# From attention to the experts: order of gathers, casts and ring loads, a threshold search through powers of two, and silu through ln and exp

## What was changed

Four parts. (1) The pool's queue: chunks 0 and 1 are loaded at the projection's start, six casts are spread over the projection's tiles, chunks 3 and 4 follow its last matmul and chunk 2 the logits; the first two gathers come next, and the last six casts after them. 35 chunks instead of 34 are cast ahead. (2) The first two tiles of x are asked for when the last head's queries and keys are done. (3) The search begins with one pass of 16 counts at halving thresholds, and 12 rounds instead of 20 follow. (4) The router's silu is taken on ACT as exp(-ln(1 + exp(-x))) instead of an add and a reciprocal on DVE.

```diff
-ITERS = 20
+GEO, ITERS = 16, 12
...
-    steps = np.array([[k * 4.0 ** -(i + 1) for k in (1, 2, 3)] for i in range(ITERS)], dtype=np.float32)
+    steps = np.array([2.0 ** -(k + 1) for k in range(GEO)]
+                     + [k * 4.0 ** -(i + 1) for i in range(ITERS) for k in (1, 2, 3)], dtype=np.float32)
...
-    NCAST = 34
+    NCAST = 35
...
             g.wait_ge(av_t, 8 * n + 1)
-            u = 12 * h + (o + min(o, 4) if h < H - 1 else o)
+            u = 12 * h + (o + min(o, 4) if h < H - 1 else o + min(o, 1))
             cast_matrix(g, u)
-            if o < 4 and h < H - 1:
+            if o < (4 if h < H - 1 else 1):
                 g.wait_ge(av_t, 8 * n + 5)
                 cast_matrix(g, u + 1)
...
+    def residual_sync(y):
+
+        y.wait_ge(qk_t, 16 * H)
+        load_xr(y, 0)
+        load_xr(y, 1)
...
                 v.wait_ge(sg_s, q + 1)
-                v.tensor_scalar_add(s_sig[1][:], s_sig[0][:], 1.0)
-                v.drain()
-                v.reciprocal(s_sig[1][:], s_sig[1][:])
-                v.drain()
                 v.tensor_mul(s_t1s[:, q * 512:(q + 1) * 512], pr1[:], s_sig[1][:]).then_inc(t1_v, 1)
...
-                s.activation(s_sig[0][:], pr1[:], AF.Exp, scale=-1.0).then_inc(sg_s, 1)
+
+                s.activation(s_sig[0][:], pr1[:], AF.Exp, scale=-1.0)
+                s.drain()
+                s.activation(s_sig[0][:], s_sig[0][:], AF.Ln, bias=1.0)
+                s.drain()
+                s.activation(s_sig[1][:], s_sig[0][:], AF.Exp, scale=-1.0).then_inc(sg_s, 1)
...
+        junk = (s_m256, s_gt, s_eq, s_gts, s_eqs, s_sm)
+        v.tensor_scalar(s_geo[:], s_steps[:, 0:GEO], top, None, ALU.mult)
+        v.drain()
+        for k in range(GEO):
+            if k % 6 == 0 and k:
+                v.drain()
+            ins = v.tensor_scalar(junk[k % 6][:], s_probs[:], s_geo[:, k:k + 1], None, ALU.is_gt, ALU.add,
+                                  accum_out=s_cntb[:, k:k + 1])
+        ins.then_inc(cnt_v, 1)
+        v.wait_ge(cnt_t, 1)
+        v.scalar_tensor_tensor(s_geov[:], pcnt[0][:, 0:GEO], 255.5, s_geo[:], ALU.is_ge, ALU.mult)
+        v.drain()
+        v.reduce_max(lo, s_geov[:], AX.X)
+        v.drain()
+        v.tensor_max(m, lo, s_geo[:, GEO - 1:GEO])
+        v.drain()
+        v.tensor_scalar(s_step[:], s_steps[:, GEO:GEO + 3 * ITERS], m, None, ALU.mult)
+        v.scalar_tensor_tensor(lo, s_geo[:, GEO - 1:GEO], -(2.0 ** -26), lo, ALU.mult, ALU.add)
         for it in range(ITERS):
...
     def ffn_pool(g):
+
+
+        load_chunk(g, 0)
+        load_chunk(g, 1)
+        for k in range(6):
+            g.wait_ge(x2_v, 2 * k + 2)
+            cast_matrix(g, 12 * H - 3 + k)
+        g.wait_ge(proj_t, 2 * NT)
+        load_chunk(g, 3)
+        load_chunk(g, 4)
         g.wait_ge(lg_t, 1)
+        load_chunk(g, 2)
         for i in range(3):
             g.wait_ge(x2_out[i], 16 * ((NT - i + 2) // 3))
             g.wait_ge(x2n_out[i], 16 * ((NT - i + 2) // 3))
-        for c in range(1, RING):
-            load_chunk(g, c)
-        for u in range(12 * H, 3 * NCAST):
-            cast_matrix(g, u)
         gather(g, 0)
         gather(g, 1)
+        for u in range(12 * H + 3, 3 * NCAST):
+            cast_matrix(g, u)
...
     def pool_program(g):
         attn_pool(g)
         stage_end(g, 1)
-        load_chunk(g, 0)
-        for k in range(4):
-            g.wait_ge(x2_v, 4 * k + 1)
-            cast_matrix(g, 12 * (H - 1) + 8 + k)
         ffn_pool(g)
```

More of the change, by code:

```diff
@@ L45, in host_constants @@
         "c_list": listrow.reshape(128, 1280).astype(bfdt),
-        "c_steps": np.broadcast_to(steps.reshape(1, -1), (128, 3 * ITERS)).copy(),
+        "c_steps": np.broadcast_to(steps, (128, GEO + 3 * ITERS)).copy(),
     }
@@ L70, in build_program @@
     low16 = dram_in("c_low16", (128, 128))
-    listrow = dram_in("c_list", (128, 1280), BF16); steps = dram_in("c_steps", (128, 3 * ITERS))
+    listrow = dram_in("c_list", (128, 1280), BF16); steps = dram_in("c_steps", (128, GEO + 3 * ITERS))
     out_t = nc.dram_tensor("out", [T, D], F32, kind="ExternalOutput")
@@ L93, in build_program @@
     s_list = sb("s_list", [128, 1280], BF16)
-    s_steps = sb("s_steps", [128, 3 * ITERS], F32)
+    s_steps = sb("s_steps", [128, GEO + 3 * ITERS], F32)
     s_rsbc = sb("s_rsbc", [128, 256], F32)
@@ L175, in build_program @@
     s_step = sb("s_step", [128, 3 * ITERS], F32)
-    s_cntb = sb("s_cntb", [128, 4], BF16)
+    s_geo = sb("s_geo", [128, GEO], F32)
+    s_geov = sb("s_geov", [128, GEO], F32)
+    s_cntb = sb("s_cntb", [128, GEO], BF16)
     s_tk = sb("s_tk", [128, 32], F32)
@@ L771, in attn_pool, with load_xr @@
             g.wait_ge(av_t, 8 * n + 1)
-            u = 12 * h + (o + min(o, 4) if h < H - 1 else o)
+            u = 12 * h + (o + min(o, 4) if h < H - 1 else o + min(o, 1))
             cast_matrix(g, u)
-            if o < 4 and h < H - 1:
+            if o < (4 if h < H - 1 else 1):
                 g.wait_ge(av_t, 8 * n + 5)
                 cast_matrix(g, u + 1)
+    def load_xr(y, n):
+        y.dma_start(s_xr[n % 2][:], xre[n]).then_inc(xr_in[n % 2], 16)
+    def residual_sync(y):
+        y.wait_ge(qk_t, 16 * H)
+        load_xr(y, 0)
+        load_xr(y, 1)
     def proj_sync(y):
[L781 to L785, removed]
         for s in range(NT):
@@ L789, in proj_sync @@
             if s + 2 < NT:
-                load_xr(s + 2)
+                load_xr(y, s + 2)
             y.wait_ge(x2n_s, s + 1)
@@ L905, in select_tensor @@
         t.matmul(pcnt[1][:, 0:1], s_sum16[:], s_tk[:, 2:3], start=True, stop=True).then_inc(mx_t, 1)
-        for it in range(ITERS):
+        t.wait_ge(cnt_v, 1)
+        t.matmul(pcnt[0][:, 0:GEO], s_sum16b[:], s_cntb[:, 0:GEO], start=True, stop=True).then_inc(cnt_t, 1)
+        for it in range(1, ITERS + 1):
             t.wait_ge(cnt_v, it + 1)
@@ L946, in select_vector @@
         v.drain()
-        v.tensor_scalar(s_step[:], s_steps[:], top, None, ALU.mult)
-        v.tensor_scalar_mul(lo, top, -(4.0 ** -ITERS))
+        junk = (s_m256, s_gt, s_eq, s_gts, s_eqs, s_sm)
[16 more added lines that the diff above has]
+        v.scalar_tensor_tensor(lo, s_geo[:, GEO - 1:GEO], -(2.0 ** -26), lo, ALU.mult, ALU.add)
         for it in range(ITERS):
@@ L954, in select_vector @@
             for k in range(3):
-                ins = v.tensor_scalar((s_m256, s_gt, s_eq)[k][:], s_probs[:], col(16 + k), None, ALU.is_gt, ALU.add,
+                ins = v.tensor_scalar(junk[k][:], s_probs[:], col(16 + k), None, ALU.is_gt, ALU.add,
                                       accum_out=s_cntb[:, k:k + 1])
             ins.then_inc(cnt_v, 1)
-            v.wait_ge(cnt_t, it + 1)
-            v.tensor_scalar(s_tk[:, 20:23], pcnt[it % 2][:, 0:3], 255.5, None, ALU.is_ge, ALU.add, accum_out=m)
+            v.wait_ge(cnt_t, it + 2)
+            v.tensor_scalar(s_tk[:, 20:23], pcnt[(it + 1) % 2][:, 0:3], 255.5, None, ALU.is_ge, ALU.add, accum_out=m)
             v.drain()
@@ L1312, in sync_program @@
         head_sync(y)
+        residual_sync(y)
         stage_end(y, 1)
```

## What the kernel has to compute

```python
x = x + _layernorm(attn(_layernorm(x)))                     # 8 heads, d_head 128, D = 1024
x = x + _layernorm(ffn(_layernorm(x)))
# ffn, per sequence:
logits = silu(h @ router_w1) @ router_w2                    # 1024 -> 128 -> 16 experts
probs = softmax(logits.T, axis=-1)                          # over the 2048 tokens
w, idx = top_k(probs, 256); w = w / (w.sum(-1) + 1e-9)
g = silu(h[idx] @ w1) * (h[idx] @ w2)                       # 1024 -> 2048, per expert
out = zeros.at[idx].add((g @ w3) * w)                       # 2048 -> 1024
```

## The kernel as it stood

| | before |
|---|---|
| median of 3 runs | 2558.46 us (2556.09 to 2565.27) |
| profiled execution: time, span | 2558.54 us, 2557.0 us |
| busy: PE, DVE, ACT, POOL | 78%, 38%, 32%, 8% |
| q0, the pool's DMA queue | 243.55 MB, 61.9% of 16 engines' span |
| q1, the sync and scalar DMA queues | 169.88 MB, 20.2% of 16 engines' span |
| HBM | 586.34 MB read, 153.09 MB written |

### Profiler output for the unedited kernel

The page is one execution under the profiler, slowest core; times in us unless marked ns, Lnnn a source line. Parts: engine busy times, 40 slices in busy tenths (PEclk is TensorE's granted clock), DMA queues, the critical chain, the costliest instruction groups (busy, mean ns, idle before and its releaser), DMA issues.

```text
span 2557.0 us, 41488 instructions; the slowest of 8 cores (2527.3 to 2557.0 us)
## 1 busy us (share of the span) xinstructions
PE 1997.5 (78%) x15169; PEld 1445.3 (57%) x15328; DVE 981.1 (38%) x2482; ACT 827.8 (32%) x1099; POOL 208.4 (8%) x294
## 2 busy tenths in 40 slices
PE   3699999999999999988874119967786886877860
PEld 2367777777777777776432017745564664555540
DVE  3544454544454545533455703212221221222116
ACT  4245555555555455565443001100000000000005
POOL 0000000000000000000001001111111111111000
PEclk8899999999999999999987559989997898998995
DMA  6578796859485767595844987999999999999997
GB/s 163 165 95 104 92 108 100 108 100 115 93 116 99 109 102 112 77 133 103 196 146 110 161 124 166 237 235 234 229 217 230 228 233 225 235 224 230 232 258 274
DMA packets 65496, 416.81 MB, mean 163 GB/s; under 512 B 10162, under 2 KB 10708, under 8 KB 37460
## 3 DMA queue, kind: packets, MB, share of 16 engines
q0 software_dynamic: 30816, 243.55, 61.9%
q1 hardware_dynamic: 33120, 169.88, 20.2%
q10 hardware_dynamic: 1364, 0.70, 0.1%
HBM read 586.34 MB, written 153.09 MB: 289 GB/s over the span
## 4 chain that ended last, share of the span: by engine, by line
PE 57%; DMA 18%; another core or an unknown queue 9%; DVE 6%; issue 4%; ACT 2%; DVEq 2%; ACTq 1%; POOL 1%; POOLq 0%; SPq 0%
PE pA L617 18%; DMA s_w1c<-w 13%; PE pS L537 8%; PE pF L571 7%; PE pY L1158 5%; PE pG L1143 5%; PE pV L1143 4%; PE pF L583 4%; DMA s_w2c<-w 2%; DVEq L341 2%; PE pF L425 1%; DMA s_wv<-wv 1%; DVE s_oh L1083 1%; DMA s_xr<-x 1%
## 5 line engine op out<-in xcount | busy, mean ns | idle before, releaser
L725 ACT ACTIVATE s_et<-pS,s_bias 128x1024 bf16<-128x1024 f32 x512 | 569.6, 1113 | 479.6 <-PE pS L537 477.8
L617 PE MATMUL pA<-s_v,s_et 128*128 128x257 bf16 x4096 | 549.0, 274 | 18.6 <-DVE s_oc L642 8.0
L617 PEld LDWEIGHTS pA<-s_v,s_et 128*128 128x128 bf16 x4096 | 389.5, 98 | 134.9 <-issue 61.8
L1143 PE MATMUL pG<-s_xgT,s_w1c 128*128 128x256 bf16 x2048 | 258.7, 290 | 129.8 <-DMA s_w1c<-w 128.2
L1195 ACT ACTIVATE s_gs<-pG 128x512 bf16<-128x512 f32 x128 | 76.4, 597 | 863.7 <-PE pG L1143 862.5
L537 PE MATMUL pS<-s_qt,s_kt 128*128 128x256 bf16 x2048 | 309.4, 274 | 2.0 <-issue 1.5
L1143 PEld LDWEIGHTS pG<-s_xgT,s_w1c 128*128 128x128 bf16 x2048 | 211.3, 104 | 169.7 <-issue 134.3
L1227 DVE TENSOR_TENSOR s_hb<-pV,s_gs 128x512 bf16<-128x512 f32 x128 | 88.4, 691 | 475.6 <-PE pV L1143 473.8
L1158 PE MATMUL pY<-s_w3c,s_hb 128*128 128x512 bf16 x960 | 232.9, 398 | 37.3 <-DMA s_w3c<-w 34.3
L1143 PE MATMUL pV<-s_xgT,s_w2c 128*128 128x256 bf16 x2048 | 237.3, 275 | 20.8 <-DMA s_w2c<-w 20.7
L1143 PEld LDWEIGHTS pV<-s_xgT,s_w2c 128*128 128x128 bf16 x2048 | 201.2, 99 | 62.0 <-issue 27.0
(11 more groups left out here) (204 smaller groups left out, 1636.5 us busy)
## 6 DMA issues: line engine op xcount, KB each, us to landing
sc_w<-w POOLq DMA_DIRECT2D x102, 1024.0 KB, 12.0
s_w1c<-sc_w SPq DMA_DIRECT2D x34, 1024.0 KB, 17.9
s_w2c<-sc_w SPq DMA_DIRECT2D x34, 1024.0 KB, 25.8
s_w3c<-sc_w SPq DMA_DIRECT2D x34, 1024.0 KB, 34.0
s_w1c<-w POOLq DMA_DIRECT2D x30, 1024.0 KB, 46.7
s_w2c<-w POOLq DMA_DIRECT2D x30, 1024.0 KB, 55.6
s_w3c<-w POOLq DMA_DIRECT2D x30, 1024.0 KB, 65.0
s_xstage<-x SPq DMA_DIRECT2D x16, 512.0 KB, 5.0
```

The source lines that it names most:

```text
L617: ins = t.matmul(pA[qt][:, 0:257], s_et[q % 4][:, i * 256 + qt * 128: i * 256 + qt * 128 + 128], s_v[h % 2][:, kt * 257:(kt + 1) * 257], s ...
L725: s.activation(s_et[q % 4][:], pS[q % 2][:], AF.Exp, bias=s_bias[:, h % 2:h % 2 + 1], scale=SCALING).then_inc(exp_s, 1)
L1143: ins = t.matmul(banks[f // 2][:, (f % 2) * 256:(f % 2 + 1) * 256], wc[c % RING][:, f * 1024 + j * 128: f * 1024 + j * 128 + 128], xgT[:, ...
```

## Forecast, written ahead of the run

Bound by a serial chain from last projection tile to first expert, then by full DMA engines. First expert about 62 us sooner, less 19 for casts, plus 10 for a cast chunk: about 50 us net, 2,510 us, range 2,485 to 2,542.

## Measured

Faster: a run takes 1.2% less time than it did.

The kernel after took 2,532.35 us (median of 4 runs) against 2,561.69 us for the kernel before beside it (also 4): a ratio of 0.9883, 95% interval 0.9854 to 0.9912, so about 29 us less. The time lies in the range given.

What follows compares the result with a forecast made beforehand.

Steps and rivals of the forecast that it cites:

- First term: Logits to first expert: gather's 37 us wait removed, search 20 us shorter less about 10 for the new pass; 47 us.
- The gather's wait: Before the first expert: indices ready at 1469.9 wait until 1507.0 behind the pool queue; gathers put ahead remove 37 us.
- Second term: Projection: about 10 us from the silu's reciprocals and adds, 5 from asking sooner for x tiles; 15 us of gain.
- The silu's 10 us: Projection chain: four reciprocals of 3.35 us, with the add before, less two short activations, save about 10 us in all.
- The other 5 us: Projection start: first residual tiles' wait cost the vector engine 12 us; 5 counted as gain, since chunks and casts share engines.
- Third term: Expert stage: six casts behind the gather cost 39 us, idle DMA takes perhaps 20, one more cast chunk saves about 10.
- The way to end slower: Projection: x tiles land after 23.65 us, each tile takes 12 instead of 8; 60 us, about 2,572 us; slower 0.04.
- the likeliest case: Whole kernel: net gain about 50 us, time 2,510 us; faster given a chance of 0.89.

## Review

### Why the forecast time held, and why terms of it did not

**The main cause.** From the end of attention on, the DMA engines stand idle for 54 us instead of 100 (projection, selection and the first experts, medians of 8 cores), while their work grew by some 15: together about the 29 us gained. With the weight loads put back behind the logits and the last casts back ahead of the gathers, on another chip, idle is 69 us, and the kernel still took 0.992 of the time before (0.988 to 0.9965), some 20 us less. So 31 us of the idle went without these two moves: the projection is 12 us shorter there (179.8 to 167.5 us, of which the silu's rows explain 10) and holds six casts instead of four. No run takes those parts out singly.

The two moves took the other 15 us of idle. What they are worth in time is not settled: 10 us by the ratios, whose intervals overlap (0.988, 0.985 to 0.991, with the moves), 23 by the stages of runs on two chips. They do what was forecast of them, that gathers put first would not stand behind casts and that weights asked for early would be there in time: the first expert no longer waits for a gather that stands behind the pool queue's loads and casts, and selection, from the logits to the first expert, fell from 136.4 to 78.9 us. With both undone it took 139.8 us although the search was already shorter, as the indices lay ready for 48 us. But most of this was paid back: the projection is 17 us longer with the moves than without them, the experts 21. And either move alone is enough: with the casts put back ahead of the gathers the kernel took 2,521 us, with the weight loads put back behind the logits 2,519, both less than the 2,532 with both moves.

**The accounting that held.** The time from attention's end is DMA work (the share times the length) plus DMA idle; that is so by definition, and useful because work hardly moves: over the three stages it is 1,195 to 1,198 us in the kernel after and in four runs with one thing changed in the queue's order, whose sums lie between 1,223 and 1,264 us (before the change it was 1,183). Six runs, each with the queue's order or the number of cast chunks changed, came out within some 10 us of the time it gave; the stages of the run with both moves undone gave some 15 us more. Its prices do not explain all of the growth in work. Two more casts lie behind attention's end (the third went into attention): 17 us at 8.3 each, a price worked out below. The reload of their chunk costs 9.7, and one chunk that is no longer cast while it is loaded saves 18.4. That is 8 of some 15 us. (The last two by the two queues' shares and bytes in the 850 us of full DMA before the change: 38.1% for 105.09 MB and 63.1% for 91.94 MB, 3.15 MB a chunk.)

**First term, the chain between logits and expert: 47 us forecast, 57.5 measured.** The gather's wait (37 us) went as read, and the search lost 12.5 us (52.7 to 40.2) against 10. The rest went with DMA engines that had been idle when the gather was issued (a share of 0.11 in the 36 us ahead of it, 1.02 before the change): its rows landed and were turned 12.8 us after it (1461.06 to 1473.87) instead of 21.1 us (1507.05 to 1528.13).

**Second term, the projection: 15 us of gain forecast, 4.8 us of loss measured. This step failed.** The silu's 10 us were there (2.5 us for each group of four tiles). The other 5 us rested on a wrong reading: the wait of 23.65 us, of which the vector engine lost 12, was put down to the first tiles of x, which the change asks for sooner. But it was the third tile's, which is asked for behind the first add, before the change and after; the first two had been in time, so that asking sooner for them could gain nothing. And the loss by loads beside the tiles of x was put far too low: with two chunks in flight instead of one the third tile is waited for as before, and the fourth as well, 26.5 us in all against 8.6. With chunk 1 alone moved behind the projection the wait was 7.8 us, the projection 166.6 us (13 us shorter than before), and the kernel 2,511 us.

**Third term, what the expert stage gives back: 9 us forecast, 22.9 measured. The mechanism was right, a price was not.** Six casts behind the gather were put at 39 us, by the queue's mean of 6.5 us per MB over the whole kernel, less 20 us of idle that they would fill, less 10 us for one chunk more that comes cast. They did fill the idle (21 to 1 us), but they cost some 50 us: with the casts ahead of the gather the experts took 31 us less and had 19 us more idle, 8.3 us for each of six (with the weight loads behind the logits in both, the same working gives 7.1, on two chips). The chunk's saving is 18.4 - 9.7 = 9 us, and 50 - 20 - 9 = 21 is near the 22.9 measured. By these prices the 35th chunk was no gain, as three casts more are paid in the full stage: with 34 chunks instead of 35 the experts took 12 us less (the kernel 0.982 of before, interval 0.975 to 0.989, against 0.988, 0.985 to 0.991; the ratios alone don't part the two).

**The way to end slower**, tiles of x landing after 24 us throughout the projection, was half right: on every core the vector engine waited for the third and the fourth tile, on three cores for one more (3 to 5 us), and then no longer.

**The time** came out at 2,532 us, 22 above the likeliest case: 20 us from the projection and 14 from the expert stage, less 10 that the chain gave beyond its forecast, make 24. The errors hardly cancelled; the range, 32 us wide on that side, took them up.

### What to carry to other kernels

Where a long stage is bound by DMA, write the stretch ahead of it as DMA work plus DMA idle, and judge a move by the idle time that it fills: a transfer moved into a hole costs no DMA time, one moved into the full stage costs its own price, and two moves that fill the same hole do not add up. Preparing data ahead, as the casts do, paid here only while the preparation itself fell into idle time. And a prefetch asked for sooner needs a look at the small loads beside it: chunk 1 cost 15 to 20 us by standing beside tiles of half a megabyte. Before a load is asked for sooner, count which one is waited for: here it was the third, and the first two were moved.

### What the runs showed of the hardware

How long a tile of 0.5 MB on the sync queue takes to land depends on what is in flight beside it. Loads of x from 1205 to 1270 us, count and median us to landing, before (core 2) and after (core 1):

```profile
s_xr<-x SPq DMA_DIRECT2D x7, 512.0 KB, 6.9
```

```profile
s_xr<-x SPq DMA_DIRECT2D x4, 512.0 KB, 22.2
```

Before the change one of the seven took 23.65 us, with the rest of chunk 0 and a cast beside it. In the kernel after the fourth tile, with chunk 1 and a cast beside it, took 29 to 37 us on the 8 cores; with chunk 1 moved behind the projection 6 to 17. The Trainium skill states in "Trainium Kernel Development and Optimization", section "Key Constraints", that transfers issued from the sync, scalar and pool queues run on the same 16 DMA engines and interleave. The trace agrees: in the 36 us in which that tile was under way on core 1 the share of the engines is 1.01, and chunk 1, the cast and the tile landed in turn, at 1256.7, 1264.7 and 1266.9.

One price per MB for a queue does not hold: q0 as a whole shows 6.5 us per MB, in the full stage (loads with cast, gathers and scatters) 5.8, and a cast from DRAM to DRAM, which writes 1,024 KB, 7 to 8 us by the estimates above.
